# Second attention of a two-layer model: turning keys and queries by DMA in place of TensorE

### What is the reference?

```python
def _L1_xattn_ref(x, latents, mask, ...):       # x: context, latents: the running rows
    xn = layernorm(x, ln_x_g, ln_x_b)
    ln = layernorm(latents, ln_l_g, ln_l_b)
    q = heads(ln @ Wq)
    kv = jnp.concatenate([xn @ Wkv, ln @ Wkv], axis=1)
    k, v = heads(kv[..., keys]), heads(kv[..., values])
    qn = rmsnorm(q, qn_g) * scale
    kn = rmsnorm(k, kn_g)
    sim = jnp.einsum('bhid,bhjd->bhij', qn, kn)
    sim = jnp.where(padded_mask[:, None, None, :], sim, max_neg)
    attn = jax.nn.softmax(sim, axis=-1)
    out = jnp.einsum('bhij,bhjd->bhid', attn, v)
    return rows(out) @ Wout + bout
```

### What was edited?

The six tiles of a unit are turned by DMA transposes that SyncE issues, straight from `natural` into the stack, one DMA of 128 x 1024 elements of 16 bits for each; the eight transposes on TensorE, the PSUM bank and VectorE's copy fall away. The copy of the high half is an event of its own (`ck`, `cq`), which waits for the transpose. ScalarE's split (`hi`) waits until the transposes of the unit before have landed. The copy of the attended rows goes from ScalarE to VectorE. The second exponential of a head whose low part VectorE forms is an event of its own (`x`). The order of a unit is new: in its third step the last transposes and the copies of the queries (`tq1`, `cq0`, `cq1`) stand in front of the maxima (`m`). Some semaphores are merged.

```diff
-TURNED_BY = "V"
-ATTENDED_BY = "A"
+ATTENDED_BY = "V"
 ORDER = [
-    "r00 norm2 s00 L00 s01 P1 w0 tk0 norm3 hi2 k0 w1 n L01 hi3 low2 m s10 s11 dk0 tk1 r01 k1 a r10 r11 low3 dk1",
-    "norm4 s00 tk2 r00 hi4 w0 m P1 r01 s01 L00 a w1 tk3 norm5 hi5 L01 n k2 s10 s11 r10 tq0 r11 low4 tq1 dk2 low5",
-    "P1 L00 s00 k3 w0 s01 dk3 o q0 m do L01 s10 r00 w1 dq0 n r01 s11 r10 q1 v0 r11 dq1 dv0 root a",
-    "s00 P1 w0 a v1 L00 s01 m norm0 norm1 r00 dv1 s10 L01 w1 r01 hi0 r10 low0 hi1 low1 s11 v2 n dv2 v3 dv3 r11",
+    "tk0 norm2 norm3 s00 s01 r00 ck0 L00 x00 x01 hi2 P1 L01 k0 m r01 tk1 hi3 w0 norm4 n s10 dk0 w1 low2 r10 k1 s11 r11 dk1 a",
+    "s00 x00 L00 tk2 low3 P1 s01 x01 r00 ck1 tk3 r01 a m s10 w0 L01 hi4 s11 w1 norm5 hi5 r10 n low4 r11 k2 ck2 dk2",
+    "low5 L00 s00 ck3 s01 tq0 k3 w0 tq1 o cq0 do x00 x01 cq1 q0 m L01 s10 dk3 dq0 w1 n a P1 q1 r00 r01 dq1 v0 dv0 s11 root r10 r11",
+    "s00 P1 L00 a x00 v1 dv1 s01 x01 s10 r00 w0 norm0 r01 norm1 w1 hi0 hi1 m n low0 v2 s11 v3 L01 dv2 low1 r10 r11 dv3",
 ]
-MISC = ("k", "q", "v", "tk", "tq", "o", "m", "a")
+MISC = ("k", "q", "v", "o", "m", "a")
...
-            def copy_high(event, use, par):
-
-                sp.wait_ge(misc_taken[use[0]], use[1] + 1)
+            def turn(event, u, par):
+
                 name, t, _ = event
+                j = t + (KT if name == "tq" else 0)
+                sp.wait_ge(low_done, 6 * u + j + 1)
+                stack = k_stack[par] if name == "tk" else q_stack[par]
+                sp.dma_start_transpose(stack[:, :, P * t:P * t + P], natural[:, j].rearrange("p h c -> p (h c)")).then_inc(turned_in[j % 2], 16)
+
+            def copy_high(event, u, par):
+
+                name, t, _ = event
+                j = t + (KT if name == "cq" else 0)
+                sp.wait_ge(turned_in[j % 2], 16 * (3 * u + j // 2 + 1))
...
-            def turn(event, use, u):
-                name, t, _ = event
-                j = t + (KT if name == "tq" else 0)
-                bank, ready = emptied(use)
-                pe.wait_ge(low_done, 6 * u + j + 1)
-                for h in range(HU):
-                    mm = pe.transpose(bank[:].bitcast(F16)[:, P * h:P * h + P], natural[:, j, h, :], ident16[:])
-                mm.then_inc(ready, 1)
...
-            def high(u, par, j, start=None):
-
-                if j == 0 and start is not None:
-
-                    for bank in range(MBANKS):
-                        act.wait_ge(misc_taken[bank], start[bank])
+            def high(u, par, j):
+
+                if not (isinstance(u, int) and u == 0):
+
+                    act.wait_ge(turned_in[j % 2], 16 * (3 * (u - 1) + 3))
...
                             act.activation(p_hi[p % 2][i][:, at, :], scores[n % SBANKS][:], ACT.Exp).then_inc(exp_done, 1)
                             if LOWS[i] == "P":
                                 act.activation(probs[i][:, at, :], scores[n % SBANKS][:], ACT.Exp).then_inc(exp_done, 1)
-                            else:
-                                act.wait_ge(exp_done, 2 * (HALVES * b + n) + 1)
-                                act.activation(scores[n % SBANKS][:], scores[n % SBANKS][:], ACT.Exp).then_inc(exp_done, 1)
+                        elif name == "x":
+
+                            i, half = event[1:]
+                            whole = scores[(HALVES // (2 * PU) * s + PLACES * i + half) % SBANKS][:]
+                            act.wait_ge(exp_done, EXPS * q + half + 1)
+                            act.activation(whole, whole, ACT.Exp).then_inc(full_done, 1)
...
-            def take_turned(event, use, par):
-
-                name, t, _ = event
-                bank, taken = filled(use)
-                stack = k_stack[par] if name == "tk" else q_stack[par]
-                dve.tensor_copy(stack[:, :, P * t:P * t + P].bitcast(F32), bank[:].rearrange("p (h t) -> p h t", h=HU)).then_inc(taken, 1)
```

More of the change, by code:

```diff
@@ L83, in normed, with identity @@
     return ins
-def identity(nc, pool, ident32, ident16, ident_b, sem, done):
-    pool.memset(ident32[:], 0.0).then_inc(sem, 1)
-    pool.wait_ge(sem, 1)
+def identity(nc, pool, ident32, ident16, ident_b, done):
+    pool.memset(ident32[:], 0.0).then_inc(done, 1)
+    pool.wait_ge(done, 1)
     pool.affine_select(out=ident32[:], in_=ident32[:], compare_op=ALU.not_equal, fill=1.0, base=0,
-                       pattern=[[-1, P]], channel_multiplier=1).then_inc(sem, 1)
-    pool.wait_ge(sem, 2)
+                       pattern=[[-1, P]], channel_multiplier=1).then_inc(done, 1)
+    pool.wait_ge(done, 2)
     pool.tensor_copy(ident_b[:], ident32[:]).then_inc(done, 1)
@@ L123, in project_layer0 @@
         ctx_in, w_in, mask_k_in = sem("ctx_in"), sem("w_in"), sem("mask_k_in")
-        made, ident_done = sem("made"), sem("ident_done")
+        ident_done = sem("ident_done")
         var_done, root_done = sem("var_done"), sem("root_done")
@@ L191, in _ @@
             nc.gpsimd.memset(keep["nothing"][:], 0.0)
-            identity(nc, nc.gpsimd, ident32, ident16, keep["ident_b"], made, ident_done)
+            identity(nc, nc.gpsimd, ident32, ident16, keep["ident_b"], ident_done)
             nc.gpsimd.tensor_scalar(keep["ident_m"][:], ident32[:], MASKED, None, ALU.mult).then_inc(ident_done, 1)
@@ L237, in _ @@
                 else:
-                    pe.wait_ge(ident_done, 2)
+                    pe.wait_ge(ident_done, 4)
                     pe.wait_ge(norm_done, g + 1)
@@ L1272, in plan_step @@
             keep = not (last and s == 2 * PU - 1)
+        elif name == "x":
+            keep = there(0)
         elif name in ("w", "n") or word in ("L10", "L11", "P1"):
@@ L1282, in plan_step @@
                 of = 2
-            elif name in ("tk", "tq", "v", "dv", "norm", "hi", "low"):
+            elif name in ("tk", "tq", "ck", "cq", "v", "dv", "norm", "hi", "low"):
                 of = 1
@@ L1301, in unit_start @@
     out, turns = [], [("tk", t, 0) for t in range(KT)] + [("tq", t, 0) for t in range(QT)]
+    copies = [("c" + name[1:], t, u) for name, t, u in turns]
     for name, t in KQ:
@@ L1310, in unit_start @@
             out.append(turns[j - 2])
+        if j > 2:
+            out.append(copies[j - 3])
     one = [(name, t, 1) for name, t in KQ]
-    out += [turns[4], ("low", 5, 0), one[0], turns[5], ("d", one[0])]
+    out += [turns[4], copies[3], ("low", 5, 0), one[0], turns[5], copies[4], copies[5], ("d", one[0])]
     for job in one[1:4]:
@@ L1431, in attend_layer1 @@
         mixed = mix[:, :, 0:QT * (D1 + 1)].rearrange("p i (t c) -> p i t c", t=QT)
-        cleared, fixed, biased = sem("cleared"), sem("fixed"), sem("biased")
+        cleared, fixed = sem("cleared"), sem("fixed")
         misc_ready, misc_taken = [sem(f"misc_ready{i}") for i in range(MBANKS)], [sem(f"misc_taken{i}") for i in range(MBANKS)]
+        turned_in = [sem(f"turned_in{i}") for i in range(2)]
         summed_sq, inv_done, normed, hi_done, low_done, v_high = (sem(n) for n in (
@@ L1440, in attend_layer1 @@
         max_in = [sem(f"max_in{i}") for i in range(2)]
-        scored, exp_done, weighed, inverted, att_done = (sem(n) for n in (
-            "scored", "exp_done", "weighed", "inverted", "att_done"))
+        scored, exp_done, full_done, weighed, att_done = (sem(n) for n in (
+            "scored", "exp_done", "full_done", "weighed", "att_done"))
+        EXPS = PLACES * sum(1 + (by == "P") for by in LOWS)
         lo_done = [sem(f"lo_done{i}") for i in range(2)]
@@ L1466, in _ @@
         def _(sp):
-            sp.wait_ge(cleared, 6)
+            sp.wait_ge(cleared, 4)
             for par in range(2):
@@ L1478, in masks @@
                                  mask.to_broadcast((1, HU // 2, S))).then_inc(mask_in[par], 16)
-            def copy_high(event, use, par):
-                sp.wait_ge(misc_taken[use[0]], use[1] + 1)
+            def turn(event, u, par):
                 name, t, _ = event
+                j = t + (KT if name == "tq" else 0)
[6 more added lines that the diff above has]
+                sp.wait_ge(turned_in[j % 2], 16 * (3 * u + j // 2 + 1))
                 cols = slice(P * t, P * t + P)
-                if name == "tk":
+                if name == "ck":
                     dma = sp.dma_start(k_high[par][0:D1, :, cols], k_stack[par][0:D1, :, cols])
@@ L1499, in _ @@
                 if event[0] in ("tk", "tq"):
-                    copy_high(event, use, 0)
+                    turn(event, 0, 0)
+                elif event[0] in ("ck", "cq"):
+                    copy_high(event, 0, 0)
                 elif event[0] == "m":
@@ L1514, in batch @@
                         if event[0] in ("tk", "tq"):
-                            copy_high(event, use, 1 - hf)
+                            turn(event, UB * b + hf + 1, 1 - hf)
+                        elif event[0] in ("ck", "cq"):
+                            copy_high(event, UB * b + hf + 1, 1 - hf)
                         elif event[0] == "m":
@@ L1529, in _ @@
                 rows = xr[:, 4 * g:4 * g + 4, :]
```

(37 more changed lines are left out.)

### Where does the old version spend its time?

The page is one execution under the profiler, slowest core; times in us unless marked ns, Lnnn a source line. Parts: engine busy times, 40 slices in busy tenths (PEclk is TensorE's granted clock), DMA queues, the critical chain, the costliest instruction groups (busy, mean ns, idle before and its releaser), DMA issues. The chain is left out here.

```text
span 1163.8 us, 26435 instructions
## 1 busy us (share of the span) xinstructions
PE 962.2 (83%) x9571; PEld 617.0 (53%) x9571; DVE 855.8 (74%) x2003; ACT 793.1 (68%) x1567; POOL 641.2 (55%) x572
## 2 busy tenths in 40 slices
PE   2699899557999965699988988998898888769885
PEld 1366666423444432266666666666666667644374
DVE  7778787457666677588888898888889887567731
ACT  2277887777545453599899898989989897743031
POOL 4145444432778843376678675667866566302425
PEclk9899999866999986799999999999999999969898
DMA  7411110040000001011111011111101111060150
GB/s 266 74 15 17 24 20 0 4 153 8 21 21 26 14 1 24 10 25 29 29 29 29 15 24 21 29 29 29 30 15 25 19 30 29 2 249 1 48 145 23
DMA packets 76241, 46.55 MB, mean 40 GB/s; under 512 B 55160, under 2 KB 73063, under 8 KB 75310
## 3 DMA queue, kind: packets, MB, share of 16 engines
q1 hardware_dynamic: 74696, 42.32, 15.3%
q0 software_dynamic: 1440, 2.82, 0.7%
HBM read 26.44 MB, written 8.77 MB: 30 GB/s over the span
## 5 line engine op out<-in xcount | busy, mean ns | idle before, releaser
L1551 POOL TENSOR_TENSOR e_p_lo<-e_probs,e_p_hi 128x1024 f16<-128x1024 f32 x64 | 136.4, 2132 | 119.8 <-ACT e_probs L1844 119.8
L1910 DVE TENSOR_REDUCE e_neg_max<-e_row_scores 128x1 f32<-128x512 f32 x256 | 167.2, 681 | 7.2 <-PE e_row_scores L1623 6.0
L1842 ACT ACTIVATE e_p_hi<-e_scores 128x512 f16<-128x512 f32 x256 | 152.6, 596 | 10.2 <-PE e_scores L1727 7.2
L1534 POOL TENSOR_TENSOR e_raw<-e_raw,e_inv 128x512 f32<-128x512 f32 x90 | 93.3, 1044 | 74.1 <-DVE e_inv L1882 74.1
L404 POOL TENSOR_TENSOR b_p_lo<-b_probs,b_p_hi 128x512 f16<-128x512 f32 x64 | 74.0, 1156 | 96.8 <-ACT b_probs L555 95.8
L1639 PE MATMUL e_mix<-e_v_cols,e_p_hi 128*128 128x65 f16 x1024 | 108.1, 193 | 21.1 <-POOL e_p_lo L1551 20.5
L1726 PE MATMUL e_scores<-e_q_stack,e_k_stack 128*128 128x256 f16 x512 | 124.1, 274 | 0.2 <-DMA e_q_high<-e_neg_rows 0.2
L1727 PE MATMUL e_scores<-e_q_high,e_k_high 128*128 128x256 f16 x512 | 123.7, 273 | 0.0
L1639 PEld LDWEIGHTS e_mix<-e_v_cols,e_p_hi 128*128 128x128 f16 x1024 | 95.1, 96 | 34.6 <-POOL e_p_lo L1551 31.4
L1623 PE MATMUL e_row_scores<-e_k_high,e_q_high 65*128 65x512 f16 x256 | 97.8, 389 | 17.3 <-DVE e_neg_max L1910 14.8
L797 POOL TENSOR_TENSOR c_h_lo<-c_hidden,c_h_hi 128x512 f16<-128x512 f32 x68 | 78.7, 1157 | 55.8 <-ACT c_h_hi L1003 54.7
(11 more groups left out here) (399 smaller groups left out, 2905.4 us busy)
## 6 DMA issues: line engine op xcount, KB each, us to landing
e_k_high<-e_k_stack SPq DMA_DIRECT2D x64, 128.0 KB, 2.6
e_q_high<-e_q_stack SPq DMA_DIRECT2D x32, 128.0 KB, 2.6
w<-in_w SPq DMA_DIRECT2D x2, 2048.0 KB, 10.3
c_w<-in_w SPq DMA_DIRECT2D x17, 192.0 KB, 2.4
placed_scratch<-in_no_rows SPq DMA_DIRECT2D x1, 2313.0 KB, 18.8
a_mask_q<-in_mask_q SPq DMA_DIRECT2D x4, 512.0 KB, 7.9
a_mask_k<-in_mask_k SPq DMA_DIRECT2D x1, 2048.0 KB, 14.4
parts_scratch<-a_parts SPq DMA_DIRECT2D x8, 256.0 KB, 2.4
```

What stands on the lines that cost most here:

```text
L1534: nc.gpsimd.tensor_tensor(raw[par][:, j], raw[par][:, j], bc(inv[:, HU * j:HU * j + HU], (P, HU, D1), 2), ALU.mult).then_inc(normed, 1)
L1551: nc.gpsimd.tensor_tensor(p_lo[buf][i][:], probs[i][:], p_hi[buf][i][:], ALU.subtract).then_inc(lo_done[i], 1)
L1842: act.activation(p_hi[p % 2][i][:, at, :], scores[n % SBANKS][:], ACT.Exp).then_inc(exp_done, 1)
L1910: dve.tensor_reduce(neg_max[buf][:, 2 * i + qt:2 * i + qt + 1], row_scores[qt % RBANKS][:], AX.X, ALU.max, negate=True).then_inc(max_done, 1)
```

### What were the times without the change?

| | |
|---|---|
| time, median of 3 runs | 1161.01 us (1159.17 to 1162.64) |
| the profiled execution's span | 1163.8 us |
| PE busy | 962.2 us, 83% |
| DVE busy | 855.8 us, 74% |
| ACT busy | 793.1 us, 68% |
| POOL busy | 641.2 us, 55% |
| second attention | from about 450 to 985 us of the span |

### What happened to the run time?

The edit cost 2.6% of the run time.

The changed kernel takes 1189.56 us (1188.71 to 1192.66, 4 runs) against 1160.71 us: the ratio is 1.0256, 95% interval 1.0241 to 1.0271. It is 29 us slower, where 28 us faster was forecast, and outside the range. The profiled execution's span is 1186.9 us. One of the six executions of experiment 7 was in a slower state of the chip (1396.9 us); its ratio leaves it out, and its median of 1155.0 us would be 1154.3 us without it.

What follows compares the result with a forecast made beforehand. In the second attention TensorE, 90% busy, was taken to set the pace, with ScalarE and VectorE close behind. 1161 us, less 40 for work taken off, plus 12 for waits, gave 1133 us, range 1105 to 1165.

Steps and rivals of the forecast that it cites:

- the work taken off: Second attention: transposes off TensorE, copies off VectorE, attended rows off ScalarE; 2.7 us less per unit, 40 us over 15 units.
- 12 us more for waits: Second attention: 0.8 us of waits per unit for the last transpose's chain and the looser fit of three equally loaded engines.
- VectorE's load: Second attention: VectorE goes from 28.4 to 25.9 us per unit, six copies removed and four copies of attended rows added.
- A transpose's own time: DMA transpose of 256 KB on SyncE's queue: estimated at 3 to 5 us from the ordinary copy of half its size.
- the right chain: Last transpose of a unit: low part 1.2 us, transpose, copy 2.6 us, then row scores of the next unit.
- The second wait: SyncE's queue: the third step's maxima are issued behind the last transpose; no separate size given.
- The prediction's rival: Transposes of 6 us or more hold SyncE's queue; TensorE waits 4 us more per unit; about 1181 us; slower had 0.17.
- at the 90% that TensorE reached before: Second attention: with ScalarE busiest at 27.6 us, a unit would take 30.6 us, 2.7 less, at that busy share.

Runs made afterwards that it cites:

- experiment 7: The changed kernel with its 96 DMA transposes left out and the stacks staying zero: 1154.99 us, ratio 0.9960 to the kernel before.

### Why was the prediction wrong?

The change turns keys and queries by DMA instead of on TensorE, moves the copy of the attended rows to VectorE and gives the unit a new order. It was forecast at 1133 us: 40 us less for the work taken off, 12 us more for waits. It took 1189.6 us against 1160.7. The main cause of the loss is the DMA transposes: with all of them left out, and the order and all other work as changed, the kernel took 1155.0 us, 34.6 us less. And the gain that should have paid for them was hardly there: this kernel without any turning is only 5.7 us faster than the kernel before. So in place of 40 us less and 12 us more it was 6 us less and 35 us more.

**The work taken off was sized right, VectorE's load was not.** The 48 transposes per unit left TensorE (61.3 us in all) and the six copies left VectorE; the attended rows cost VectorE 414 ns each, close to the 370 ns taken for them from ScalarE. By this VectorE should have been 2.5 us less busy per unit, an estimate of 40 us over 16 units; its busy time fell from 855.8 to 845.3 us. The new order puts its chain of 12 small instructions for the inverse roots of the norms beside an operation of GpSimd that holds it up: from 480 to 1000 us 14 such chains took 33.8 us before and 60.1 us in the changed kernel.

**A transpose's own time was right, what it does to the path was mis-sized.** It was put at 3 to 5 us and lands after 3.2 to 3.6 us (medians). The prediction named the right chain, low part, transpose, copy, row scores of the next unit, and charged 0.8 us of waits per unit for it and for the looser fit. The transposes cost 34.6 us, over 15 units 2.3 us each. From 480 to 1000 us TensorE waited 21.8 us for the query copies at the end of this chain, and 14.2 us for the small DMAs that place the maxima; together 36.0 us, where the kernel without turning shows 0.8 us. The second wait was named as well: SyncE issues in order, so a copy that waits for its transpose holds up the maxima behind it. Here ScalarE has the maxima ready at 753.94 us, SyncE issues them at 756.13 behind two query copies, and TensorE stands 3.09 us until such a copy has landed (start us, us, then instructions merged):

```profile
753.70 0.24 ACT L1791 CAST e_neg_rows<-e_misc 4x128 f16<-4x128 f32 x1
```

```profile
750.74 2.82 SPq L1492 DMA_TRANSPOSE e_q_stack<-e_natural  x2
754.36 1.73 SPq L1503 DMA_DIRECT2D e_q_high<-e_q_stack  x2
756.13 0.65 SPq L1510 DMA_DIRECT2D e_q_high<-e_neg_rows  x1
```

```profile
758.13 0.77 PE L1633 MATMUL e_row_scores<-e_k_high,e_q_high 65*128 65x512 f16 x2 [3.09 <-DMA e_q_high<-e_q_stack]
```

How much of the cost is the transposes' latency and how much this order of issue was not separated by a run. The prediction's rival had this mechanism, but asked for transposes of 6 us or more that hold the queue all the time, and 4 us of waits per unit; 3.4 us were enough for 2.3 us per unit. That its 1181 us lies near the measured time is partly luck, as it counted on the gain that did not come.

**The step that failed most is "at the 90% that TensorE reached before".** After the change ScalarE was to be the busiest engine with 27.6 us of work per unit; at a busy share of 90% this made a unit of 30.6 us in place of 33.3, and 40 us in all. No engine gets near that share. In the kernel without any turning, which has no transposes on TensorE and none by DMA, TensorE is busy 85% from 480 to 1000 us, ScalarE and VectorE 83% each (439.5, 432.5 and 434.1 of 520 us), and the 40 us are 5.7. By the two sizes taken alone, as an estimate: 40 us of gain against 35 us for the transposes would still have been some 5 us faster, and 6 us of gain against 12 us of waits is 1167 us, slower. So this step alone turns the sign, and the transposes' cost makes most of the distance.

**Where the gain went, as the traces have it.** TensorE waits more. In the changed kernel it waited 41.8 us for VectorE's maxima (10.2 us before), in the kernel without turning 48.3 us, since the chain of roots stands in front of the last two maxima of a unit: up to 3.5 us at a time in the first, 3.4 us in nearly every unit in the second. And its own matmuls take longer. Of the profiled executions, the one without turning is 12.6 us shorter (1151.2 us against 1163.8). In it TensorE is busy 927.4 us in place of 962.2, 34.8 us less, though 61.3 us of transposes are gone: 26.5 us have come back as longer matmuls (the 1024 of each of the three lines of the weighing of the values, 323.6 us before, take 352.0 us), and its idle time is up from 201.6 to 223.8 us. Its page:

```profile
PE 927.4 (81%) x8803; PEld 587.6 (51%) x8803; DVE 848.3 (74%) x1971; ACT 764.6 (66%) x1503; POOL 646.1 (56%) x576
```

**Behind a stand the clock is lower.** The longer matmuls go with a lower granted clock. Windows of the kernel without turning, 4 us each (length, busy us of PE, PEld, DVE, ACT, POOL, then granted clock, DMA share, GB/s): TensorE is busy 0.56 of 4 us behind the roots, and in the next 4 us the granted clock is 0.59, so most of them ran at the lower of its two levels, 1.2 GHz.

```profile
708.00:712.00 4.00, 3.93 (x26) 2.42 (x26) 3.93 (x7) 3.71 (x9) 1.46 (x1) 1.00 0.00 0
712.00:716.00 4.00, 0.56 (x9) 0.39 (x8) 3.69 (x12) 2.14 (x5) 1.69 (x3) 0.99 0.00 0
716.00:720.00 4.00, 4.00 (x55) 3.16 (x52) 3.79 (x9) 1.52 (x4) 4.00 (x5) 0.59 0.00 0
```

The changed kernel shows the same at one of its stands:

```profile
728.00:732.00 4.00, 1.90 (x37) 1.57 (x38) 3.80 (x11) 1.69 (x4) 2.48 (x3) 0.89 0.00 2
732.00:736.00 4.00, 4.00 (x32) 2.42 (x30) 3.28 (x8) 2.05 (x6) 3.79 (x4) 0.68 0.01 2
```

From 480 to 1000 us the mean granted clock was 0.99 before, 0.94 in the changed kernel and 0.95 without turning (the windows of these 520 us, in this order):

```profile
480.00:1000.00 520.00, 463.55 (x5711) 330.24 (x5710) 441.71 (x903) 453.12 (x933) 357.21 (x270) 0.99 0.14 25
```

```profile
480.00:1000.00 520.00, 419.58 (x4683) 287.31 (x4681) 411.97 (x833) 411.48 (x837) 345.59 (x264) 0.94 0.40 67
```

```profile
480.00:1000.00 520.00, 439.54 (x5075) 310.07 (x5074) 434.09 (x880) 432.51 (x887) 359.42 (x271) 0.95 0.14 25
```

Without turning, 0.04 of clock over 520 us is an estimate of 21 us of full-speed TensorE time, near the 26.5 us above. That the clock and the longer waits are where the missing gain went, and that the new order is to blame for both, is read from the traces and not shown by an experiment: the old order without any turning was not run.

**Moving the chain of roots did not bring the gain back.** With the roots behind the maxima the kernel took 1181.5 us, and TensorE waited 26.8 us for the attended rows; with these on ScalarE as well it took 1181.6 us and waited 28.5 us for the bank of the values. Without turning, the same two moves gave 1154.3 us, within 1 us of the kernel with turning alone left out, and 31.9 us of wait for that bank. Each time the wait behind the roots only changed its name. With GpSimd's clashing operation moved out from beside the roots, also without turning, the wait for the maxima fell from 48.3 to 23.0 us, that for GpSimd's low part rose from 0.4 to 24.6 us, and the time was 1153.6 us. Which order would turn the freed work into time stays open. What did not do it is shown: the place of the attended rows (1189.4 us with them alone back on ScalarE), the place of the roots, and GpSimd's work beside them.

**Neither half of the change stands alone.** The old order with DMA transposes took 1254.6 us, and the new order with the turning on TensorE 1323.1 us, both slower than either whole kernel. In the first of these the attended rows stayed on VectorE, the places of the copies and of the second exponentials had to be chosen anew, and others were not tried.

### What carries over to other kernels?

Where three engines are busy 85 to 90% and pass banks to each other, work taken off one of them is not time won until the order lets that engine use it; here 61 us off TensorE, with nothing put in their place, were worth 6 us, and a busy share read before a new order does not hold after it. A step moved to a DMA costs its latency wherever its result is wanted within a few microseconds: 3.4 us of transpose in front of a 2.6 us copy cost 2.3 us per unit of some 33 us. On a queue that issues in order, it also costs what stands behind the copy that waits for it. When a wait vanishes and the time does not move, look for the same wait at the next instruction behind the same producer.

### What did the runs show of the hardware?

**GpSimd can hold up VectorE for a whole instruction.** An instruction of VectorE on 128 x 48 elements, 189 ns alone, took 2.0 us while GpSimd's subtraction of 128 x 1024 elements (2.13 us) ran, and ended within 0.03 us of it. In the kernel without turning, VectorE's starts at 744.02 us and ends at 746.02, GpSimd's ends at 745.99:

```profile
743.80 0.19 DVE L1872 TENSOR_SCALAR e_halved<-e_sum_sq 128x48 int32<-128x48 int32 x1
744.02 2.00 DVE L1873 TENSOR_SCALAR e_inv<-e_halved 128x48 int32<-128x48 int32 x1
746.06 0.21 DVE L1875 TENSOR_TENSOR e_newton<-e_inv 128x48 f32<-128x48 f32 x1
```

```profile
743.86 2.13 POOL L1567 TENSOR_TENSOR e_p_lo<-e_probs,e_p_hi 128x1024 f16<-128x1024 f32 x1 [5.83 <-ACT e_probs L1835]
```

With GpSimd's subtraction moved away the 14 instructions like it from 480 to 1000 us fell from 28.0 to 2.6 us. The instruction in front of it, at 743.80, began before GpSimd did and took its 0.19 us. The Trainium skill, page SBUF — State Buffer, section "SBUF: two separate sides", states that the two engines share a pair of ports as an exclusive lock: of a VectorE instruction in a 2-port performance mode or with two inputs in SBUF, and a GpSimd instruction, the one that starts first gets the pair for the whole instruction, and the other blocks. The row at 744.02 agrees with it, if this instruction is of such a kind, which no run here shows. That VectorE can hold up GpSimd is not shown either: GpSimd's subtraction took its usual 2.13 us though it began beside the instruction at 743.80.

**A DMA transpose holds its issuing queue for longer.** On SyncE's queue a transpose of a tile took 1.32 to 1.38 us (medians) and a copy of the high half 0.60 to 0.67 us. The landing of the copies of the queries, next to the transposes, stayed at 2.6 us, that of the keys went from 2.6 to 2.8 us.
